# A transformer layer on one core: combine weights multiplied by GpSimd, a new planned order, fewer and larger q/k transfers, and one PSUM bank for two head groups

## What was changed

- `had` moves from DVE to POOL. It is the same product of the same tiles.
- The planner gets other durations and lags, other due times (`OFF`, `SHIFT`), and `STAY` goes from 20.0 to 4.9. Every engine's list changes.
- The q and k parts are stored as the six pieces that the load wants: a store repeats a part for each piece that uses it. A store of k or of one window of q is six DMAs (from 64 partitions, with 3, 2 or 1 copies) where it was three; a load is two DMAs of 48 rows where it was twelve of 8. To allow it the columns of the q and k weights are sorted by head pair.
- The value sums VA get 16 columns more, and a product of 32 columns is read 16 columns earlier or later for an odd or an even head group, so that two groups add into one `opsum` bank. `oevac`, `oT` and `ocopy` are done once for two groups.

```diff
-PART_PAIRS = [(0, 0), (0, 1), (1, 0), (1, 1), (0, 2), (2, 0)]
+PART_PAIRS = [(0, 1), (0, 0), (0, 2), (1, 0), (1, 1), (2, 0)]
+Q_PIECES = [slice(0, 3), slice(3, 5), slice(5, 6)]
+K_PIECES = [slice(1, 6, 2), slice(0, 5, 4), slice(2, 3)]
...
-        put(("kst", b), "sp", 1.85, ("ksplit", b, 1), later(old("kld", b - 1, PIECES - 1), 2.0))
-        for j in range(PIECES):
-            put(("kld", b, j), "sp", 0.6, (("kst", b), 1.8), old2("expa", b - 2, 1, NG - 1, len(EXP_UNITS[1]) - 1))
+        put(("kst", b), "sp", 3.9, ("ksplit", b, 1), later(old("kld", b - 1), 4.5))
+        put(("kld", b), "sp", 0.7, (("kst", b), 1.9), old2("expa", b - 2, 1, NG - 1, len(EXP_UNITS[1]) - 1))
...
-                put(("had", b, u), "dve", 0.72, ("sq", b, u), (("bc", b, routed_of(u)), 2.2))
+                put(("had", b, u), "pool", 1.15, (("sq", b, u), 0.24), (("bc", b, routed_of(u)), 2.4))
...
-SWITCH, STAY = 0.1, 20.0
-STARTUP, PERIOD = 40.0, 105.0
-OFF = {"att0": 0.0, "att1": 55.0, "ffn0": 79.0, "ffn1": 192.0, "prep": -38.0, "post": -16.0, "max": -37.0}
-UNIT_T = 4.0
-AHEAD = {"pe": 0.1, "dve": 0.0, "act": 0.1, "pool": 0.0, "sp": 0.0}
+SWITCH, STAY = 0.09, 4.9
+STARTUP, PERIOD = 40.0, 103.4
+OFF = {"att0": -46.6, "att1": 49.2, "ffn0": 109.3, "ffn1": 163.9, "prep": -51.0, "post": -32.9, "max": -44.2}
+UNIT_T = 3.8
+AHEAD = {"pe": 0, "act": 0.19, "dve": 0, "pool": 0.38, "sp": 0.29}
+SHIFT = {"mT": -13.9, "pv": 6.3, "dn": 25.0, "had": 4.6, "red": -9.3, "fill": -5.8, "mfin": 13.6, "rows": 3.0, "ocopy": -9.6, "exp": -5.6, "oT": -4.2}
...
+            def store_pieces(dst, parts, pieces, signal):
+
+                for a, js in enumerate(pieces):
+                    for e in range(2):
+                        to = dst[e, js].rearrange("j d q s -> (d q) j s")
+                        _, n, size = to.shape
+                        sp.dma_start(to, parts[HALF * e:HALF * e + HALF, a].unsqueeze(1).to_broadcast([HALF, n, size])).then_inc(signal, 16)
...
-                for a in range(3):
-                    sp.dma_start(Kd[a].rearrange("e d q s -> q (e d) s"), Kparts[:, a, :]).then_inc(s_kd, 16)
+                store_pieces(Kd, Kparts, K_PIECES, s_kd)
...
-                    r = HALF * e + j * HS
-                    sp.dma_start(KA[r:r + HS, b % 2, :, :], Kd[PART_PAIRS[j][1], e]).then_inc(s_ka, 16)
+                    r = HALF * e
+                    sp.dma_start(KA[r:r + ROW_CONST, b % 2, :, :], Kd[e].rearrange("j d q s -> (j d) q s")).then_inc(s_ka, 16)
...
+            def hidden(b, u):
...
+                pool.tensor_tensor(H[:, m % NHB, :], RV[:, m % NRV, :], WB[:, r % NWB, :], ALU.mult).then_inc(s_had, 1)
...
                 for h in range(G):
+                    v0 = 32 * (NH * c + G * g + h) + 16 * (1 - g % 2)
                     ins = pe.matmul(opsum[32 * h:32 * h + 32, t0 - WIN * w:t0 - WIN * w + nt],
-                                    VA[:, c, G * g + h, :], PT[:, pv_number(b, w, g, k) % NPT, h, 0:nt],
-                                    start=(c == 0), stop=(c == 2 * w + 1), skip_group_check=True)
+                                    VA[:, v0:v0 + 32], PT[:, pv_number(b, w, g, k) % NPT, h, 0:nt],
+                                    start=(c == 0 and g % 2 == 0), stop=(c == 2 * w + 1 and g % 2 == 1), skip_group_check=True)
...
-                dve.tensor_tensor(H[:, m % NHB, :], RV[:, m % NRV, :], WB[:, r % NWB, :], ALU.mult).then_inc(s_had, 1)
```

More of the change, by code:

```diff
@@ L123, with kind_engine @@
 PVS = [(w, g, k) for w in range(NW) for g in range(NG) for k in range(len(PV_STEPS[w]))]
+LAG = {"pe": 0.24, "dve": 0.16, "act": 0.17, "pool": 0.15, "sp": 0.15}
+ON = {"act": ("evac", "expa", "oevac", "et", "aTe", "xhe", "sco", "relu", "sq", "cTe", "devac", "whigh"),
+      "pe": ("fill", "max", "mT", "exp", "pv", "oT", "aT", "proj", "xT", "logits", "up", "dn", "cT", "yT"),
+      "pool": ("rstd1", "had", "split", "tailw", "ao", "rstd2", "parts"),
+      "sp": ("xload", "kst", "kld", "qst", "qld", "xres", "rows", "cst", "bc", "yst")}
+def kind_engine(kind):
+    return next((e for e, kinds in ON.items() if kind in kinds), "dve")
 def work():
@@ L131, in put @@
     def put(name, eng, us, *behind):
-        W[name] = (eng, us, [x if len(x) == 2 and isinstance(x[0], tuple) else (x, 0.15) for x in behind if x])
+        W[name] = (eng, us, [x if len(x) == 2 and isinstance(x[0], tuple) else (x, LAG[kind_engine(x[0])]) for x in behind if x])
     def later(x, us):
@@ L156, in work @@
                 old("ksplit", b - 1, 1) if a == 0 else old("evac", b - 1, "s"))
[L157 removed]
+            put(("sums", b, a), "dve" if first else "pool", 2.0 if first else 3.0, ("tails", b, a))
         for k in range(2):
[L159 removed]
+            put(("ksplit", b, k), "dve", 1.1 if k else 1.65, ("sums", b, 0), later(old("kst", b - 1), 2.0), ("ksplit", b, 0) if k else None)
@@ new lines, in work @@
+                put(("ocopy", b, w, half), "dve", 0.4, (("oT", b, w, half), 0.24))
+            put(("td", b, w), "dve", 0.24, ("mfin", b, w, NG - 1), old("et", b - 1, w))
+            put(("et", b, w), "act", 0.2, ("td", b, w), old("tailw", b - 1, w), old("den", b - 1, w))
+            put(("tailw", b, w), "pool", 1.15, ("et", b, w), ("evac", b, "t"), old("aT", b - 1, w))
+            chain = [("den", "dve", 1.25, ("ocopy", b, w, NG // 2 - 1), ("et", b, w)),
+                     ("ao", "pool", 2.4, ("tailw", b, w)), ("aT", "pe", 0.44),
+                     ("aTe", "act", 0.48), ("proj", "pe", 0.89, (("xres", b), 5.0), old("fin", b - 1, w)),
+                     ("x1", "dve", 0.6), ("stats2", "dve", 0.88), ("aggr2", "dve", 0.5),
+                     ("rstd2", "pool", 1.05), ("apply2", "dve", 1.04), ("xT", "pe", 0.44), ("xhe", "act", 0.48),
+                     ("xle", "dve", 0.6), ("logits", "pe", 1.76, ("wlow", 0)), ("sco", "act", 0.2, old("weights", b - 1, w)),
+                     ("score", "dve", 1.58), ("pairs", "dve", 1.85), ("groups", "dve", 1.15), ("groups2", "dve", 1.0, old("cT", b - 1, w)),
+                     ("experts", "dve", 1.3), ("experts2", "dve", 0.95), ("weights", "dve", 0.5), ("parts", "pool", 0.36), ("cT", "pe", 0.44),
+                     ("cTe", "act", 0.48, later(old("cst", b - 1, w), 2.0)), ("cst", "sp", 0.4)]
@@ L257, in due, with stage_due @@
 def due(name):
+    return stage_due(name) + SHIFT.get(name[0], 0.0)
+def stage_due(name):
     kind, b = name[:2]
```

184 lines of the change are left out of this document (87 added, 97 removed).

## What the kernel has to compute

```python
qkv = x @ W_attn.T                       # x: layer norm of the input; 16 heads of 8 channels
K, V = slice sums of k and v over dyadic blocks of 4, 8, ..., 1024 tokens   # 511 sets
att_logits = einsum('bhtd,bhsd->bhts', q, K) * scale      # set s counts for token t if it ends at or before t
att_tail = sum(q * K_tail, -1) * scale                    # the 1 to 4 last tokens
att = softmax(concat([att_logits, att_tail], -1))
out = einsum('bhts,bhsd->bhtd', att[..., :-1], V) + att[..., -1:] * V_tail
x = x + out @ W_proj.T

scores = sigmoid(layernorm(x) @ gate_w.T)                 # 32 experts, 6 chosen of 4 of 8 groups
combine = chosen scores, normalised, times 2.5
h = relu(x @ up_w.T) ** 2 * combine[:, :, None]           # 32 experts of 64 units
x = x + h @ down_w + relu(x @ shared_up_w.T) ** 2 @ shared_down_w.T
```

## Where the time went without the edit

| | |
|---|---|
| median of 3 runs | 697.29 us (695.19 to 701.6) |
| the profiled execution | 699.56 us, its span 697.6 us |
| PE busy | 580.4 us (83%) |
| DVE busy | 441.1 us (63%) |
| ACT busy | 385.3 us (55%) |
| POOL busy | 122.2 us (18%) |
| granted TensorE clock, mean | 0.924 |

### One profiled run, no edit

How to read it: one execution, slowest core, us unless ns; L and a number is a source line. 1 busy time by engine, 2 the same in 40 slices (tenths; PEclk the granted TensorE clock), 3 DMA queues, 4 the chain that set the end, 5 groups by cost and what they waited for, 6 DMA issues and landing times.

```text
span 697.6 us, 10796 instructions
## 1 busy us (share of the span) xinstructions
PE 580.4 (83%) x3632; PEld 284.3 (41%) x3632; DVE 441.1 (63%) x1079; ACT 385.3 (55%) x559; POOL 122.2 (18%) x275
## 2 busy tenths in 40 slices
PE   2347888789988895899999884989998889899987
PEld 1143234344443333343555343334454343355543
DVE  2729886764798695557658782656757873335633
ACT  1211446657554472775665561666664468785665
POOL 2401225211201441111000720021010210100000
PEclk9855889979999996999999996899999999999999
DMA  7351000533512025143151243034243200244253
GB/s 167 86 175 47 4 3 2 158 97 97 118 46 66 17 89 106 47 80 105 61 167 62 80 105 71 10 76 115 66 137 105 67 17 9 81 158 125 74 179 94
DMA packets 44634, 58.75 MB, mean 84 GB/s; under 512 B 8388, under 2 KB 26084, under 8 KB 43300
## 3 DMA queue, kind: packets, MB, share of 16 engines
q1 hardware_dynamic: 44580, 58.07, 29.3%
HBM read 50.31 MB, written 7.34 MB: 83 GB/s over the span
## 4 chain that ended last, share of the span: by engine, by line
PE 56%; DVE 22%; ACT 7%; issue 7%; DMA 5%; SPq 3%; POOL 1%; DVEq 0%; ACTq 0%; POOLq 0%
PE sums_ps L1022 15%; PE ring L1010 11%; DVE MXR L1124 11%; PE sums_ps L954 9%; PE ring L961 3%; PE ring L938 3%; PE ring L876 3%; ACT PT L782 3%; DVE H L1223 3%; PE ring L933 2%; PE ring L916 2%; DMA QA<-q_parts 2%; PE ring L989 2%; DMA WB<-combine 1%; PE ring L910 1%
## 5 line engine op out<-in xcount | busy, mean ns | idle before, releaser
L782 ACT ACTIVATE PT<-ring 128x1024 f32<-128x1024 f32 x160 | 157.3, 1029 | 119.8 <-PE ring L938 119.0
L1124 DVE TENSOR_REDUCE MXR<-ring 128x4 f32<-128x1024 f32 (+2 forms) x192 | 175.1, 949 | 73.3 <-PE ring L916 72.6
L1022 PE MATMUL sums_ps<-H,wdown 128*128 128x512 f32 x288 | 148.8, 614 | 10.5 <-DVE H L1223 10.1
L1223 DVE TENSOR_TENSOR H<-RV,WB 128x512 f32<-128x512 f32 x128 | 89.4, 706 | 81.2 <-ACT RV L793 69.9
L840 ACT ACTIVATE RV<-ring 128x512 f32<-128x512 f32 x144 | 84.6, 594 | 72.3 <-PE ring L1010 69.9
L954 PE MATMUL sums_ps<-PT,VA 128*32 128x512 f32 (+1 forms) x768 | 92.9, 576 | 0.4 <-ACT PT L782 0.2
L1010 PE MATMUL ring<-XH,WUH 128*128 128x512 f32 x144 | 88.5, 615 | 1.1 <-ACT RV L840 0.6
L793 ACT ACTIVATE RV<-RV 128x512 f32<-128x512 f32 x128 | 79.2, 628 | 2.6
L910 PE MATMUL ring<-KS,QS 64*128 64x64 bf16 (+1 forms) x384 | 40.0, 219 | 45.8 <-issue 14.3
L938 PE MATMUL ring<-QA,KA 54*128 54x512 bf16 (+1 forms) x384 | 61.8, 363 | 6.5 <-ACT PT L782 4.1
L1022 PEld LDWEIGHTS sums_ps<-H,wdown 128*128 128x128 f32 x288 | 47.5, 189 | 47.2 <-DVE H L1223 28.3
(11 more groups left out here) (128 smaller groups left out, 688.6 us busy)
## 6 DMA issues: line engine op xcount, KB each, us to landing
WB<-combine SPq DMA_DIRECT2D x256, 128.0 KB, 2.9
QA<-q_parts SPq DMA_DIRECT2D x96, 64.0 KB
q_parts<-Qparts SPq DMA_DIRECT2D x24, 128.0 KB
KA<-k_parts SPq DMA_DIRECT2D x48, 64.0 KB
XP<-in_x_dram SPq DMA_DIRECT2D x4, 512.0 KB, 6.8
X<-in_x_dram SPq DMA_DIRECT2D x4, 512.0 KB, 5.4
out_dram<-OT SPq DMA_DIRECT2D x8, 256.0 KB, 3.1
k_parts<-Kparts SPq DMA_DIRECT2D x12, 128.0 KB
```

What stands on the lines that cost most here:

```text
L782: act.activation(dst, src, ACT.Exp, scale=SCALE).then_inc(s_expa, 1)
L1022: pe.matmul(dsum, wdown[:, CHUNKS[n], :], H[:, m % NHB, :], start=(n == 0), stop=(n == NCH - 1)).then_inc(s_dn, 1)
L1124: ins = dve.reduce_max(MXR[:, g, i, :, q0:q0 + nq], pair("max", b, w, g, n)[:, :, at:at + ns * nq].rearrange("p e (q s) -> p e q s", s=ns) ...
L1223: dve.tensor_tensor(H[:, m % NHB, :], RV[:, m % NRV, :], WB[:, r % NWB, :], ALU.mult).then_inc(s_had, 1)
```

## On the chip

Faster: a run takes 6.1% less time than it did.

The changed kernel takes 653.43 us (median of 4 runs, 650.5 to 654.81), the one before on the same chip 696.24 us (median of 4): ratio 0.939, 95% interval [0.936, 0.943], 43 us less. The profiled executions are 699.56 and 650.5 us.

The account below looks back on a forecast made before the run. PE's own work was taken to set the pace, with DVE a close second and holes; -19 - 10 - 30 - 5 + 10 - 2 - 3 = -59 from the 697.3 median gave 638 us, range 612 to 682.

Parts of the forecast that it names:

- The three holes: PE's waits before the first maxima of batches 1 to 3, 20.6 us together, covered by more work: -19 us.
- The slow clock: PE's half clock for 8 and 11 us after holes goes away with them: -10 us (0 to -11).
- DVE without products: 128 products leave DVE's queue: reductions -25, products' places in the chain -9, together taken as -30 us.
- the sign that I named: Profile sign: DVE's share of the chain outside the first 100 us at half of what it was.
- DVE was not the limit: Rival: reductions only come last in a ring of banks, so relieving DVE gives nothing: +30, 668 us; chance 0.13.
- One bank for two groups: 64 of 128 transposes of OS, 10.7 us of PE, go with their evacuations: -5 us (0 to -10.7).
- Turns: 102 more switches between row numbers on PE at 0.10 us each: +10 us (0 to +15).
- The start: `ksplit` comes before the weights' low parts, but twice as many stores precede the first load: -2 us (+3 to -3).
- The end: More work covers the last weights' 3.50 us landing before the `dn` that needs them: -3 us (0 to -4).
- DVE at 350: Profile sign: DVE near 350 us busy in the changed kernel.
- a sixth was to prove me wrong: Failure sign: the prediction is wrong if POOL's products or splits hold a sixth of the chain.
- the splits: Rival: 24 splits of maxima wait behind products in POOL's list, 3 us each, 72 on the chain: 710 us; chance 0.06.

Follow-up runs that it names:

- small_stores: Changed kernel with its lists and banks, but q's and k's parts transferred as before: three stores written once, twelve loads of 8 partitions; 681.3 us.
- old_due_times: Changed kernel with the due times, stay, shifts and other planner constants of the kernel before, planned anew; 689.5 us.
- had_on_dve: Changed kernel with the 128 products put back into DVE's list at their planned starts, all other lists the same; 651.4 us.
- double_oT: Changed kernel with PE doing each of the 64 transposes of OS twice, evacuations and copies unchanged; 658.1 us.
- stay_20: Changed kernel with only the planner's STAY at 20.0 for 4.9, giving 333 turns on PE for 388; 653.9 us.
- stats_later: Changed kernel with batch 1's statistics moved behind the first reductions of batch 0 in DVE's list; 646.4 us.
- start_order: The changed kernel with batch 1's statistics later, batch 0's q1 transfer and XP load issued last, and q's parts before the weights' low parts; 645.4 us.

## Looking back

### Why the prediction was right, and where it was not

The forecast was 638 us, the range 612 to 682, and 653.4 is inside it; so is the sign. By profiled executions -59 was forecast and -49 measured. But of the terms only some hold, and the total came near by luck.

- **The three holes, -19.** PE's waits at the first maxima went from 20.6 to 0 us. That work of the new lists covers the new transfer was right. What I left out is what stands behind q's loads: rows of maxima, for which PE now waits 2.65 and 2.32 us just ahead of two of these places. So some -16. That the new transfer is as late as the old was wrong: with the old one the same waits are 6.98 and 5.62 us, and the changed kernel loses 28 us (small_stores). I counted issue times and took 5 to 6.5 us for the landing with either. With the old loads the rows behind them land 12.45 us after their issue. Nor is closing the holes worth 19 us by itself: in old_due_times they come to 2.2 us in all, and it is only 7 us faster than the kernel before.
- **The slow clock, -10.** In the 8 us behind the first maxima (150, 265 and 402 us) the granted clock is 0.88, 1.00 and 1.00; before it was 0.50 over 8 and 11 us behind two of the holes. Behind 100 us it went from 0.95 to 0.97, some 12 us of 598 at full clock, if all of PE's work follows the clock (an estimate). About right.
- **DVE without products, -30.** This step failed. The same products cost nothing on DVE that the runs can tell: 651.4 for 653.4 us in the same lists (had_on_dve), 688.6 for 689.5 under the old due times. The chain led me astray: the reduction was the last thing that ended at many places because the list put it there, not because DVE had no time. Even the sign that I named came true: the reductions' share of the chain behind 100 us went from 7.9 to 3.6%. The rival "DVE was not the limit" was right as a mechanism. Its time, 668, was wrong, because I gave the order no gain but the holes.
- **What was missing: the order.** The due times and the constants with them are worth 36 us (37 with the products on DVE), and the holes are no part of it. It is idle time of PE in small waits: 52.5 us behind 100 us before, and after, 36.5 less the 5.0 for rows, 31.5. That is -21, which took the place of my 30 for DVE.
- **One bank for two groups, -5.** double_oT gives 4.7 for 7.5 us of PE's work; the change took away 11.3.
- **Turns, +10.** Not settled. stay_20 would give 0.11 us a turn if its busy time changed by turns alone, but its clock differs too. What it does show is that 55 fewer turns bring nothing: the waits that come with them are worth as much.
- **The start, -2.** Wrong in sign. I looked at the stores' issue and not at what stands ahead of the first reduction in DVE's list. The statistics cost 7 us (stats_later), and PE does 7.3 us less work in the first 100 us, of which some 5 us can be scatter from run to run.
- **The end, -3.** PE idles 0.9 us from 610 to 620 us, the place of the last weights, and idled 2.6 us from 660 to 675 before, where the chain has 3.50 us of their load: -1.6 or so. Not tested by itself.

Of what the prediction said the trace would show, no wait before the first maxima, POOL at 282 us with products of 1.295 us, 64 transposes and PE at 560 are as said. DVE at 350 is not, it is 380 (below). POOL holds 2% of the chain, where a sixth was to prove me wrong, and ACT 3%. In the old order POOL's products cost some 22 us, by `dn` as far as the waits show, and not by the splits.

Not settled: which of the due times makes the order good. `STAY` doesn't; the offsets, the shifts and the smaller constants (`AHEAD`, `SWITCH`, `UNIT_T`, `PERIOD`) were changed together. That the statistics' wait costs 7 us at the start is shown; why start_order's further 3 us there don't reach the end is not.

### What to carry over

When an order and the engine of some work change together, run the square (old and new order, old and new engine) before you believe either. A closed hole is a gain only if the idle time falls as a whole: in old_due_times the holes lost 18 us and PE's idle time behind 100 us only 8. An engine that ends many steps of the chain in a kernel with fixed lists may only stand late in a list: busy share and chain say where the time is, not what a faster engine would give. A transfer's worth depends on what is issued behind it in the same queue, so read the landing time of the small transfer behind it, and count how many partitions each load spans.
